# Two of eight C multiplies of a chunk move from VectorE to GpSimd, in a Mamba + MoE kernel

## The chip, the cores and the metric

The kernel runs on one NeuronCore of a Trainium2 chip. The metric is device time in microseconds, from launch to the last store. PE is TensorE, DVE VectorE, ACT ScalarE, POOL GpSimd, SP the engine that issues the DMAs.

## The reference

One layer over `x` of 4 x 256 x 64 x 64: a channel norm, a Mamba block on four groups ("chunks") of 64 channels each with a small MLP, an output projection with batch norm and SiLU, then a mixture of 8 experts with top 2. Cut to the recurrence that the change touches (the rest is projections, norms and the experts):

```
dt = softplus(x_dbl[..., :RK] @ W_dt.T + b_dt)          # RK = 4
a = exp(dt[..., None] * A)                              # 128 channels x 16 states
bx = dt[..., None] * Bm[:, :, None, :] * xc[..., None]
def step(h, inp):
    a_t, b_t, c_t = inp
    h = a_t * h + b_t
    return h, einsum('bdn,bn->bd', h, c_t)              # the C multiply and the sum over 16 states
y = ys + xc * D_par
y = (y * silu(z)) @ W_outp.T                            # then layernorm, fc1, gelu, fc2, skip
```

## The kernel before

Tokens are cut into 32 tiles of T = 512 along the sequence. A **round** `i` works on tile `i`: it goes over four **chunks** c = 0..3, each of 16 **units** u. A unit is 128 of the 2048 (channel, state) rows of a chunk over the 512 tokens; two units make a **pair** j = 0..7. The same round also carries parts of tile i-1 and i-2 (the MLP, the output projection, the experts) and of tile i+1 (its first norm). The rounds are a hardware loop, with the first and the last ones unrolled. Nothing schedules the instructions: each engine has its own list, written out by hand as `for c ... for u ...` with `if u == ...` slots, is run in that order, and waits on counting semaphores (`after(name, i, key)` waits for the event `key` of `name`).

What a pair goes through:
- SP loads dt and dt*x of its rows from a DRAM buffer (`spill`) into one of four slots of `dd`, as soon as the scan of the pair four earlier has freed the slot.
- GpSimd's `drive` (L994) multiplies by the B rows, in place in `dd`: 128x1024.
- ScalarE's `exp` (L604), one per unit, writes a = exp(A dt) into one of four PSUM banks `pa`.
- VectorE's scan (L831), one per unit, runs the recurrence in place in `pa`, from the saved state.
- VectorE's `weight` (L800, 128x1024) multiplies the pair in `pa` by the C rows into the SBUF ring `hy` of 8 units.
- ScalarE's `save` (L599) then copies the last column of both units from `pa` into `state`, and the next `exp` may overwrite the banks.
- TensorE's `reduce(c, k)` (L387) sums pairs 2k and 2k+1 over the states into the PSUM bank `py`. Reduces 0, 1 and 2 stand at units 6, 10 and 14, reduce 3 behind the units.

What feeds the next chunk: at units 1 to 7 VectorE makes xc and the softplus (L918, L853, L921, L856, L861), GpSimd multiplies dt by x (L1017, unit 7), SP writes both to `spill`, loads pair 7 of this chunk, waits for the write, and loads the next chunk's pairs. So the load of pair 0 of chunk c+1 follows unit 7 of chunk c through two transfers. GpSimd's drives run two pairs ahead: at unit 8 pair 6, at unit 10 pair 7, at unit 12 pair 0 of the next chunk, at unit 14 its pair 1.

What stands at the ends of the chunks, behind unit 14's reduce on TensorE:
- chunk 0: fc1 (`yn_s,wf_s`, four products, ScalarE's gelus L731 after them), fc2 (L450), which VectorE adds to `skip_s` (L878) at chunk 1's unit 1, ahead of its next C multiply.
- chunk 1: two of the second matmuls of the experts (`down`, L415), then the variance of the tail's norm (`sq,mean_s`), whose square ScalarE makes (L718).
- chunk 2: experts 0 and 1 (`tn_s,w_s`), reduce 3, fc1, experts 2 and 3, each followed by ScalarE's gelu (L593, L731). ScalarE then goes on to exp (3, 2).
- chunk 3: the last expert's two products (`tn_s,w_s`), which ScalarE evacuates (L588) before it does four gelus (L741) and goes on to exp (0, 2) of the next round.

Of the kernel before, what the change touches and what calls it, by code (L numbers as in the profile page):

```python
# [8 lines left out]
ALU = mybir.AluOpType  # L9
# [71 lines left out]
SLOTS = 4  # L81
AHEAD = 2
_two = [((c, j), 0) for c in range(CH) for j in range(PAIRS)]
_ahead = [((c, j), 0) for c in range(CH) for j in range(PAIRS) if c or j >= AHEAD] + [((0, j), -1) for j in range(AHEAD)]
_exp = [((c, u), 0) for c in range(CH) for u in range(UNITS) if c or u >= 2] + [((0, u), -1) for u in range(2)]
_saved = [((CH - 1, PAIRS - 1), 1)] + [(k, 0) for k, _ in _two[:-1]]
_pairs = [(0, 1), (2, 0)]
# [11 lines left out]
def _ga_lag(c, n):  # L99
# [23 lines left out]

    gd_evac=_gd, weighted=[(e, 2) for e in range(4, 8)], scan=_unit, hc_mul=_two, conv=[((c, k), lag) for c, lag in _prep_in for k in range(KC - 1)],
    yd=_shifted, cap=_prep_in, cap_o=[(0, 1)], sp_err=_prep, sp_round=_prep, xc=_prep, sp_sum=_prep, dt=_prep,
    centred=[(0, 1)], centred_h=[(0, -1)], o=[(0, 1)], x1=[(0, 1)], tn=[(0, 1)], xn=[(0, -1)], topk=[(k, 1) for k in range(TOPK_STEPS)],

    bx=_ahead, yg=_shifted, zs=_prep, dtx=_prep, yn=_pairs, fin=[(0, 1)],

# [60 lines left out]
def build(nc, x, small, wx, wz, wdtl, wdtr, wb, wc, wo, wf1, wf2, wout, w1, w2, b2, router,  # L190
          mean256, mean64, red, iota, sele, ident, spill, out):
    with ExitStack() as ctx:
# [178 lines left out]
        def _(pe):  # L371
# [6 lines left out]
            def one(i):  # L378
                def reduce(c, k):

                    pe.wait_ge(*after("hc_mul", i, (c, 2 * k + 1)))
                    if k == 0:

                        pe.wait_ge(*after("yd", i, (c - 1) % CH))
                    for q in range(4):
                        n = c * UNITS + 4 * k + q
                        ins = mm(py[32 * q:32 * q + 32, :], red_s[:, k, :], hy[:, n % RING, :], start=(k == 0), stop=(k == 3))  # L387
                    ins.then_inc(sem["reduced"], 1)
# [158 lines left out]
        def _(act):  # L547
# [15 lines left out]
            def one(i):  # L563
# [42 lines left out]
                for c in range(CH):  # L606
                    par, late = (c + 1) % 2, on(LATE[c], i)
                    j, cx = i + (1 if c >= 2 else 0), (c + 2) % CH
                    for u in range(UNITS):
# [4 lines left out]
                        if u % 2 == 0 and (c or u) and on(0, i):  # L614
                            was = (c, u // 2 - 1) if u else (c - 1, PAIRS - 1)
                            act.wait_ge(*after("hc_mul", i, was))
                            save(*was, 0)
                            act.wait_ge(*after("saved", i, was))
                        if u + 2 < UNITS:
# [129 lines left out]
        def _(dve):  # L749
# [39 lines left out]
            def one(i):  # L789
# [29 lines left out]
                for c in range(CH):  # L819
                    par, late = (c + 1) % 2, on(LATE[c], i)  # L820
                    for u in range(UNITS):
# [160 lines left out]
        def _(pool):  # L982
# [3 lines left out]
            def one(i):  # L986
                def drive(c, j):
# [107 lines left out]
```

## Time and profile before

| what | value |
|---|---|
| median of 2 runs | 7334.91 us (7332.86 to 7336.96) |
| the profiled execution | 7337.76 us, its span 7336.2 us |
| busy, PE / DVE / ACT / POOL | 5027.8 / 5624.5 / 4139.3 / 3139.9 us |
| DMA queue q1 | 1196.90 MB, 63.4% of 16 engines |
| mean granted TensorE clock | 0.800 |
| C multiplies (DVE) / drives (POOL) | 1024 / 1024 |

Busy time is what an engine spends in instructions; waiting for semaphores and DMA is idle. The rows below come from this one execution, most of them from one round in the middle, about 3000 to 3235 us after the start. In a timeline row the bracket behind an instruction gives the idle time of its engine just before it and what ended it.

### The profile page before, as it was taken

The numbers are of one execution on the slowest core, as the hardware profiler recorded it, in microseconds if no ns is written. First come the engines' busy times: TensorE is split into PE (matmuls) and PEld (weight loads), VectorE is DVE, ScalarE is ACT, GpSimd is POOL, SyncE is SP. The second block draws the span as 40 slices with busy tenths as digits, with TensorE's granted clock in tenths as the row PEclk, the third lists the DMA queues.
The fourth block names the chain that finished last, engine by engine and source line by source line (L and its number), as shares of the span: only waits on it lengthen the run. The fifth ranks groups of instructions, "written<-read, shape, count | busy, mean of one in ns | idle before, by whom it ended". The sixth has DMA issues, their size and how long they took to land. (4 is left out here: it accounts for less than half of the span.)

```text
span 7336.2 us, 61806 instructions
## 1 busy us (share of the span) xinstructions
PE 5027.8 (69%) x12674; PEld 1639.0 (22%) x12674; DVE 5624.5 (77%) x6068; ACT 4139.3 (56%) x7116; POOL 3139.9 (43%) x1508
## 2 busy tenths in 40 slices
PE   3467666767667776676676676766776666667668
PEld 0122222222222222222222222222222222222223
DVE  5778778777887777777777877778778778777783
ACT  4556555555555555555555555555555555555553
POOL 3444444444444444444444444444444444444441
PEclk6678787878778887788877887877878788787779
DMA  6766666666666666766666666666666666666671
GB/s 163 185 176 168 162 171 167 167 165 164 163 174 165 166 161 157 184 159 166 163 164 167 168 167 169 160 156 180 162 169 159 158 177 166 162 167 164 164 180 37
DMA packets 202073, 1200.05 MB, mean 164 GB/s; under 512 B 36272, under 2 KB 37328, under 8 KB 70376
## 3 DMA queue, kind: packets, MB, share of 16 engines
q1 hardware_dynamic: 201704, 1196.90, 63.4%
q14 instruction: 353, 2.89, 0.1%
q8 instruction: 16, 0.26, 0.0%
HBM read 1112.87 MB, written 83.89 MB: 163 GB/s over the span
## 5 line engine op out<-in xcount | busy, mean ns | idle before, releaser
L994 POOL TENSOR_TENSOR dd<-dd,bs 128x1024 f32<-128x1024 f32 x1024 | 2486.2, 2429 | 3061.2 <-DMA dd<-spill 3058.4
L831 DVE TENSOR_TENSOR_SCAN pa<-pa,state,dd 128x512 f32<-128x512 f32 x2048 | 2579.7, 1278 | 927.3 <-ACT pa L604 529.7
L604 ACT ACTIVATE pa<-dd,small_s 128x512 f32<-128x512 f32 x2048 | 1376.0, 684 | 659.8 <-DMA dd<-spill 616.1
L800 DVE TENSOR_TENSOR hy<-pa,cs 128x1024 f32<-128x1024 f32 x1024 | 1247.1, 1218 | 19.0
L395 PE MATMUL ga<-tn_s,w_s 128*128 128x512 f32 x2048 | 1135.9, 699 | 14.2 <-ACT gl L590 5.3
L415 PE MATMUL gd<-hc,w_s 128*128 128x512 f32 x2048 | 1056.6, 647 | 71.2 <-DVE hc L837 71.2
L599 ACT ACTIVATE state<-pa 128x2 f32 (+1 forms) x1024 | 171.9, 168 | 1246.2 <-DVE hy L800 1187.4
L387 PE MATMUL py<-hy,red_s 128*32 128x512 f32 x4096 | 694.6, 758 | 141.0 <-DVE hy L800 141.0
L395 PEld LDWEIGHTS ga<-tn_s,w_s 128*128 128x128 f32 x2048 | 421.6, 219 | 648.5 <-issue 542.3
L415 PEld LDWEIGHTS gd<-hc,w_s 128*128 128x128 f32 x2048 | 400.2, 205 | 706.1 <-issue 586.4
L395 PE MATMUL ga<-sq,mean_s 128*128 128x512 f32 x384 | 280.5, 854 | 399.7 <-ACT sq L718 257.1
L395 PE MATMUL ga<-yn_s,wf_s 128*128 128x512 f32 x512 | 363.3, 849 | 247.5 <-ACT yn_s L581 184.3
L395 PE MATMUL ga<-xs_s,wz_s 128*128 128x512 f32 x256 | 231.3, 1002 | 311.0 <-ACT cs L675 310.6
L1017 POOL TENSOR_TENSOR v<-v,xcs 128x512 f32<-128x512 f32 x128 | 162.2, 1267 | 644.7 <-DVE v L861 644.7
L588 ACT ACTIVATE hc<-ga,small_s 128x512 f32<-128x512 f32 x256 | 174.1, 681 | 278.2 <-PE ga L395 277.8
L395 PE MATMUL ga<-xs_s,wx_s 128*128 128x512 f32 x256 | 181.1, 796 | 215.2 <-ACT bs L673 140.7
L845 DVE SCALAR_TENSOR_TENSOR za<-xh,small_s,za 128x512 f32<-128x512 f32 x384 | 289.4, 754 | 22.2 <-ACT xh L683 13.1
L1009 POOL TENSOR_TENSOR yg_s<-yg_s,zs_s 128x512 f32<-128x512 f32 x128 | 174.0, 1359 | 299.3 <-DVE yg_s L864 299.3
L395 PE MATMUL ga<-xcs,wdt_s 128*128 128x512 f32 x256 | 165.7, 734 | 190.8 <-DVE xcs L918 190.8
L593 ACT ACTIVATE hc<-ga,small_s 128x512 f32<-128x512 f32 x256 | 172.1, 685 | 163.9 <-PE ga L395 163.1
L837 DVE TENSOR_TENSOR hc<-hc,gl 128x1024 f32<-128x1024 f32 x128 | 223.8, 1752 | 40.5 <-ACT hc L741 40.5
L387 PEld LDWEIGHTS py<-hy,red_s 128*32 128x32 f32 x4096 | 89.7, 121 | 672.6 <-issue 394.2
(135 smaller groups left out, 6349.7 us busy)
## 6 DMA issues: line engine op xcount, KB each, us to landing
dd<-spill SPq DMA_DIRECT2D x1024, 768.0 KB, 6.3
dd<-spill SPq DMA_DIRECT2D x1024, 256.0 KB, 9.3
spill<-v SPq DMA_DIRECT2D x128, 512.0 KB
xn_s<-in_x SPq DMA_DIRECT2D x32, 512.0 KB, 14.6
x_s<-in_x SPq DMA_DIRECT2D x32, 512.0 KB, 13.1
out_y<-fin_s SPq DMA_DIRECT2D x64, 256.0 KB, 7.0
w_s<-in_w SPq DMA_DIRECT2D x2, 2048.0 KB
wf_s<-in_wf SPq DMA_DIRECT2D x1, 256.0 KB
```

Of the source, the lines that this page charges most:

```text
L387: ins = mm(py[32 * q:32 * q + 32, :], red_s[:, k, :], hy[:, n % RING, :], start=(k == 0), stop=(k == 3))
L395: ins = mm(bank_[:], w, r, start=(k == 0), stop=(k == len(pieces) - 1))
L415: ins = mm(gd[:], w2_s[:, e, k, m * P:m * P + P], hc[:, e, k, :], start=False, stop=(n == 15))
L588: f(hc[:, e, m, :], y, ACT.Identity, bias=col("moe_b1", 2 * e + m)).then_inc(sem["ga_evac"], 1)
L593: f(hc[:, e, m, :], full(2, ("h", e, m)), ACT.Gelu, bias=col("moe_b1", 2 * e + m)).then_inc(sem["ga_evac"], 1)
L604: f(pa[:, u % 4, :], dd[:, u // 2 % SLOTS, u % 2, 0, :], ACT.Exp, scale=col("A", group(u)[2])).then_inc(sem["exp"], 1)
L800: tt(hy[:, at:at + 2, :], pa[:, 2 * j % 4:2 * j % 4 + 2, :], cs[:, c % 2, :].unsqueeze(1).to_broadcast([P, 2, T]), ALU.mult).then_inc(sem[ ...
L831: nc.vector.tensor_tensor_scan(pa[:, u % 4, :], pa[:, u % 4, :], dd[:, u // 2 % SLOTS, u % 2, 1, :], state_at(i % PER_IMAGE, n), ALU.mult, ...
L837: tt(hc[:, e, :, :], hc[:, e, :, :], w, ALU.mult).then_inc(sem["weighted"], 1)
L845: stt(acc, xh[:, k:k + T], col("conv", k), acc, ALU.mult, ALU.add).then_inc(sem["conv"], 1)
L994: tt(at, at, bs[:, c % 2, :].unsqueeze(1).to_broadcast([P, 2, T]), ALU.mult).then_inc(sem["bx"], 1)
L1009: tt(yg[:, was, :], yg[:, was, :], zs[:, was, :], ALU.mult).then_inc(sem["yg"], 1)
```

## The change

For pairs 1 and 5 of every chunk (`BY_POOL`) the two scans write into the ring `hy` instead of `pa`. VectorE does no C multiply for them and ScalarE no save; ScalarE's next exp there waits for the scan. GpSimd gets, at unit 4 and unit 12 and behind the drive of that slot, a copy of the two end states from `hy` to `state` (event `kept`) and the multiply by the C rows in place in `hy` (event `hc_pool`). TensorE's reduce waits for `hc_mul` or `hc_pool` of each of its two pairs.

```diff
+BY_POOL = (1, 5)
+_by_dve = [(k, lag) for k, lag in _two if k[1] not in BY_POOL]
+_by_pool = [(k, lag) for k, lag in _two if k[1] in BY_POOL]
 ...
-                    pe.wait_ge(*after("hc_mul", i, (c, 2 * k + 1)))
+                    for j in (2 * k, 2 * k + 1):
+                        pe.wait_ge(*after("hc_pool" if j in BY_POOL else "hc_mul", i, (c, j)))
 ...
-                            act.wait_ge(*after("hc_mul", i, was))
-                            save(*was, 0)
-                            act.wait_ge(*after("saved", i, was))
+                            if was[1] in BY_POOL:
+                                act.wait_ge(*after("scan", i, (c, u - 1)))
+                            else:
+                                act.wait_ge(*after("hc_mul", i, was))
+                                save(*was, 0)
+                                act.wait_ge(*after("saved", i, was))
 ...
-                            nc.vector.tensor_tensor_scan(pa[:, u % 4, :], pa[:, u % 4, :], dd[:, u // 2 % SLOTS, u % 2, 1, :],
+                            to = hy[:, n % RING, :] if u // 2 in BY_POOL else pa[:, u % 4, :]
+                            nc.vector.tensor_tensor_scan(to, pa[:, u % 4, :], dd[:, u // 2 % SLOTS, u % 2, 1, :],
 ...
-                        if u % 2 and on(0, i):
+                        if u % 2 and u // 2 not in BY_POOL and on(0, i):
                             weight(c, u // 2)
 ...
+                def weight(c, j):
+
+                    if j == BY_POOL[0]:
+                        pool.wait_ge(*after("ga_evac", i, ((c - 1) % CH, "C"), back=1 if c == 0 else 0))
+                    pool.wait_ge(*after("scan", i, (c, 2 * j + 1)))
+                    at = 2 * j % RING
+                    start = (i % PER_IMAGE + 1) * N_UNITS + c * UNITS + 2 * j
+                    to = state[:, start:start + 2] if isinstance(i, int) else state[:, bass.ds(start, 2)]
+                    nc.gpsimd.tensor_copy(to, hy[:, at:at + 2, T - 1]).then_inc(sem["kept"], 1)
+                    pool.wait_ge(*after("kept", i, (c, j)))
+                    tt(hy[:, at:at + 2, :], hy[:, at:at + 2, :],
+                       cs[:, c % 2, :].unsqueeze(1).to_broadcast([P, 2, T]), ALU.mult).then_inc(sem["hc_pool"], 1)
 ...
                                 drive((c + 1) % CH, j - PAIRS)
+                        if u % 2 == 0 and u // 2 - 1 in BY_POOL and on(0, i):
+                            weight(c, u // 2 - 1)
```

On GpSimd, chunk 2 of the loop from unit 8 on, before. Names behind "waits" are the semaphores: `load0` is the load of chunk 3's pair 0, `ga_evac` its B rows.

```order
L994 TENSOR_TENSOR dd<-dd,bs 128x2x512 [waits load2]
L994 TENSOR_TENSOR dd<-dd,bs 128x2x512 [waits load3]
L991 REGISTER_ALU
L992 REGISTER_ALU [waits ga_evac]
L994 TENSOR_TENSOR dd<-dd,bs 128x2x512 [waits load0]
L1020 ISA [waits tn]
L1021 TENSOR_TENSOR fin_s<-x_s,tn_s 128x1024 [waits stored]
L994 TENSOR_TENSOR dd<-dd,bs 128x2x512 [waits load1]
```

The same place now (L1002 is the drive, L1044 the sum into `fin_s`):

```order
L1002 TENSOR_TENSOR dd<-dd,bs 128x2x512 [waits load2]
L1002 TENSOR_TENSOR dd<-dd,bs 128x2x512 [waits load3]
L999 REGISTER_ALU
L1000 REGISTER_ALU [waits ga_evac]
L1002 TENSOR_TENSOR dd<-dd,bs 128x2x512 [waits load0]
L1008 REGISTER_ALU
L1012 ISA [waits scan]
L1012 COPY state<-hy 128x2
L1013 REGISTER_ALU
L1014 TENSOR_TENSOR hy<-hy,cs 128x1024 [waits kept]
L1043 ISA [waits tn]
L1044 TENSOR_TENSOR fin_s<-x_s,tn_s 128x1024 [waits stored]
```

The copy and the multiply of pair 5 stand behind the next chunk's first drive and its wait for a load, and ahead of the sum and of the second drive.

On TensorE, the end of chunk 2 of the loop before: the variance, the reduce of pairs 4 and 5 (unit 14), then the first expert.

```order
L395 MATMUL ga<-sq,mean_s 128x512 [waits ga_evac]
L381 REGISTER_ALU
L387 MATMUL py<-hy,red_s 32x512 [waits hc_mul]
L387 MATMUL py<-hy,red_s 32x512 x3
L393 REGISTER_ALU
L395 MATMUL ga<-tn_s,w_s 128x512 [waits ga_evac]
L395 MATMUL ga<-tn_s,w_s 128x512
```

The same rows now:

```order
L399 MATMUL ga<-sq,mean_s 128x512 [waits ga_evac]
L385 REGISTER_ALU
L385 REGISTER_ALU [waits hc_mul]
L391 MATMUL py<-hy,red_s 32x512 [waits hc_pool]
L391 MATMUL py<-hy,red_s 32x512 x3
L397 REGISTER_ALU
L399 MATMUL ga<-tn_s,w_s 128x512 [waits ga_evac]
L399 MATMUL ga<-tn_s,w_s 128x512
```

No matmul moved; the reduce waits for GpSimd's multiply as well, and the expert stands behind it as before.

## Rows read from the trace of the kernel before

**Rows 1.** The page, busy us, share of the span and count by engine.
```profile
PE 5027.8 (69%) x12674; PEld 1639.0 (22%) x12674; DVE 5624.5 (77%) x6068; ACT 4139.3 (56%) x7116; POOL 3139.9 (43%) x1508
```

**Rows 2.** Groups by line: busy us, mean ns of one, then idle us before them.
```profile
L994 POOL TENSOR_TENSOR dd<-dd,bs 128x1024 f32<-128x1024 f32 x1024 | 2486.2, 2429 | 3061.2 <-DMA dd<-spill 3058.4
L800 DVE TENSOR_TENSOR hy<-pa,cs 128x1024 f32<-128x1024 f32 x1024 | 1247.1, 1218 | 19.0
...
L1087 POOL MEMSET const-float32-1.0<- 128x1 f32 x1 | 0.1, 98 | 0.0
```

**Rows 3.** Timeline of VectorE at the chunk ends: start us, duration us, instruction.
```profile
3100.96 2.47 DVE L831 TENSOR_TENSOR_SCAN pa<-pa,state,dd 128x512 f32<-128x512 f32 x2 [1.61 <-POOL dd L994]
...
3126.84 1.29 DVE L831 TENSOR_TENSOR_SCAN pa<-pa,state,dd 128x512 f32<-128x512 f32 x1 [13.20 <-ACT pa L604]
...
3183.03 1.28 DVE L831 TENSOR_TENSOR_SCAN pa<-pa,state,dd 128x512 f32<-128x512 f32 x1
...
3234.49 0.69 DVE L878 TENSOR_TENSOR skip_s<-skip_s,gd 128x512 f32<-128x512 f32 x1 [8.09 <-PE gd L450]
```

**Rows 4.** Timeline of GpSimd: the next chunk's first drive, ends of chunks 1, 2, 3, 0.
```profile
3047.73 2.84 POOL L994 TENSOR_TENSOR dd<-dd,bs 128x1024 f32<-128x1024 f32 x1 [1.70 <-DMA dd<-spill]
...
3102.54 2.37 POOL L994 TENSOR_TENSOR dd<-dd,bs 128x1024 f32<-128x1024 f32 x1 [1.80 <-DMA dd<-spill]
...
3166.41 2.36 POOL L994 TENSOR_TENSOR dd<-dd,bs 128x1024 f32<-128x1024 f32 x1 [1.75 <-DMA dd<-spill]
...
3220.71 2.36 POOL L994 TENSOR_TENSOR dd<-dd,bs 128x1024 f32<-128x1024 f32 x1 [1.95 <-DMA dd<-spill]
```

**Rows 5.** Timeline of TensorE, end of chunk 2, from the unit-14 reduce on.
```profile
3102.21 1.93 PE L387 MATMUL py<-hy,red_s 128*32 128x512 f32 x8
3104.07 4.22 PE L395 MATMUL ga<-tn_s,w_s 128*128 128x512 f32 x8
...
3112.76 3.97 PE L395 MATMUL ga<-yn_s,wf_s 128*128 128x512 f32 x8
...
3123.53 1.94 PE L450 MATMUL gd<-gl,wf_s 128*64 128x512 f32 x8
```

**Rows 6.** Timeline of ScalarE at the ends of chunks 2, 3 and 0.
```profile
3123.63 0.69 ACT L593 ACTIVATE hc<-ga,small_s 128x512 f32<-128x512 f32 x1 [1.03 <-PE ga L395]
...
3171.75 0.69 ACT L588 ACTIVATE hc<-ga,small_s 128x512 f32<-128x512 f32 x1 [1.02 <-PE ga L395]
...
3181.65 1.30 ACT L604 ACTIVATE pa<-dd,small_s 128x512 f32<-128x512 f32 x2
...
3225.30 1.26 ACT L731 ACTIVATE gl<-ga,small_s 128x512 f32<-128x512 f32 x2
...
3229.85 0.69 ACT L731 ACTIVATE gl<-ga,small_s 128x512 f32<-128x512 f32 x1 [1.02 <-PE ga L395]
```

**Rows 7.** Timeline of TensorE, ends of chunks 3 and 0.
```profile
3164.21 1.94 PE L387 MATMUL py<-hy,red_s 128*32 128x512 f32 x8
3166.08 5.64 PE L395 MATMUL ga<-tn_s,w_s 128*128 128x512 f32 x8
...
3217.99 3.56 PE L395 MATMUL ga<-yn_s,wf_s 128*128 128x512 f32 x4 [6.19 <-ACT yn_s L581]
...
3230.67 3.68 PE L450 MATMUL gd<-gl,wf_s 128*64 128x512 f32 x8 [0.85 <-ACT gl L731]
```

**Rows 8.** Timeline of TensorE, end of chunk 1.
```profile
3045.26 1.07 PE L387 MATMUL py<-hy,red_s 128*32 128x512 f32 x8
3046.26 1.98 PE L415 MATMUL gd<-hc,w_s 128*128 128x512 f32 x4
3056.79 3.77 PE L395 MATMUL ga<-sq,mean_s 128*128 128x512 f32 x4 [8.55 <-ACT sq L718]
```

**Rows 9.** Timeline of GpSimd and VectorE: one softplus step in two chunks.
```profile
3075.20 0.42 DVE L853 TENSOR_SCALAR za<-ge 128x512 f32<-128x512 f32 x1
...
3136.59 2.35 POOL L994 TENSOR_TENSOR dd<-dd,bs 128x1024 f32<-128x1024 f32 x1 [15.81 <-DMA dd<-spill]
3137.10 2.13 DVE L853 TENSOR_SCALAR za<-ge 128x512 f32<-128x512 f32 x1 [0.58 <-ACT ge L668]
```

More of the change, by code:

```diff
@@ L85 @@
 _exp = [((c, u), 0) for c in range(CH) for u in range(UNITS) if c or u >= 2] + [((0, u), -1) for u in range(2)]
-_saved = [((CH - 1, PAIRS - 1), 1)] + [(k, 0) for k, _ in _two[:-1]]
+_by_dve = [(k, lag) for k, lag in _two if k[1] not in BY_POOL]
+_by_pool = [(k, lag) for k, lag in _two if k[1] in BY_POOL]
+_saved = [((CH - 1, PAIRS - 1), 1)] + _by_dve[:-1]
 _pairs = [(0, 1), (2, 0)]
@@ L122 @@
     xs=[(0, -1)], topk_exp=[(0, 1)], late_gelu=[(e, 1) for e in range(4, 8)],
-    gd_evac=_gd, weighted=[(e, 2) for e in range(4, 8)], scan=_unit, hc_mul=_two, conv=[((c, k), lag) for c, lag in _prep_in for k in range(KC - 1)],
+    gd_evac=_gd, weighted=[(e, 2) for e in range(4, 8)], scan=_unit, hc_mul=_by_dve, conv=[((c, k), lag) for c, lag in _prep_in for k in range(KC - 1)],
     yd=_shifted, cap=_prep_in, cap_o=[(0, 1)], sp_err=_prep, sp_round=_prep, xc=_prep, sp_sum=_prep, dt=_prep,
     centred=[(0, 1)], centred_h=[(0, -1)], o=[(0, 1)], x1=[(0, 1)], tn=[(0, 1)], xn=[(0, -1)], topk=[(k, 1) for k in range(TOPK_STEPS)],
-    bx=_ahead, yg=_shifted, zs=_prep, dtx=_prep, yn=_pairs, fin=[(0, 1)],
+    bx=_ahead, hc_pool=_by_pool, kept=_by_pool, yg=_shifted, zs=_prep, dtx=_prep, yn=_pairs, fin=[(0, 1)],
     xt=[(0, -1)], xr=[(0, 1)], stored=[(0, 2), (1, 2)],
@@ L829, in one @@
                                 tail = (c, u // 2) == (CH - 1, PAIRS - 1)
-                                dve.wait_ge(*after("saved", i, (c, u // 2), back=0 if tail else 1))
-                            nc.vector.tensor_tensor_scan(pa[:, u % 4, :], pa[:, u % 4, :], dd[:, u // 2 % SLOTS, u % 2, 1, :],
+                                dve.wait_ge(*after("kept" if u // 2 in BY_POOL else "saved", i, (c, u // 2), back=0 if tail else 1))
+                            to = hy[:, n % RING, :] if u // 2 in BY_POOL else pa[:, u % 4, :]
+                            nc.vector.tensor_tensor_scan(to, pa[:, u % 4, :], dd[:, u // 2 % SLOTS, u % 2, 1, :],
                                                          state_at(i % PER_IMAGE, n), ALU.mult, ALU.add).then_inc(sem["scan"], 1)
```

## The prediction

> **What bounds the kernel now.** I read the busy shares first. VectorE is the busiest engine, 77% of the span, and GpSimd has the most room, 43% [rows 1]. Among the groups by line, the C multiply is 1024 VectorE instructions of 1.22 us, and GpSimd's drive (the same shape, both operands in SBUF) takes 2.43 us [rows 2]. By these rows alone the change is a trade: 256 of 1024 multiplies, 256 x 1.22 = 312 us, leave the busiest engine.
>
> The timeline of one steady round says where VectorE sets the pace and where it does not. Inside a chunk, between units 2 and 13, its instructions follow each other almost without a gap. At the chunk ends it waits: in chunk 2 the scan of unit 14 waits for a drive on GpSimd, and after chunk 2 the scan (3, 2) waits 13.20 us for an exp on ScalarE; after chunk 0 the sum into skip waits 8.09 us for fc2 on TensorE [rows 3]. So I followed those three ends backwards. After chunk 2, TensorE works from the reduce of its pairs 4 and 5 onward without a gap (reduce, experts, fc1, experts), and ScalarE's gelus follow it at TensorE's pace; the last one waited for TensorE, and exp (3, 2) is queued behind it [rows 5, 6]. After chunk 3 the same: reduce (3, 2), then the last expert's two products, then ScalarE's gelus, then exp (0, 2) [rows 6, 7]. After chunk 0 ScalarE's fc1 gelus are the start, and TensorE paces their second half [rows 6, 7]. In all of them **the reduce at unit 14 stands in TensorE's queue ahead of the work that sets the end.**
>
> **The change part by part.** Times are of the sample round, a loss or gain is per round, and there are 32 rounds that matter.
>
> *Removed from VectorE.* Pairs 1 and 5 save 1.1 us each (1.22 less the overlap of neighbours). Pair 5's saving falls in front of unit 14. In chunk 2 that scan already waits for the drive of pair 7 [rows 3]; chunks 0 and 3 end in the same way there, so the saving only lengthens that wait: nothing. Chunk 1 alone has slack there. Pair 1's saving comes before the softplus of unit 7, from which the spill and the next loads start, and counts in chunks 0, 1 and 2; in chunk 3 it lies ahead of an expert weighing that waits for TensorE anyway. Chunk 1's two are taken up in B below. Left: 2 x 1.1 = 2.2 us.
>
> *Moved to GpSimd.* A copy of two columns, a wait for it, a multiply. The copy's form is not in this trace: its bounds are a one-column fill, 0.1 us, and a whole 128x1024 product, 2.4 us [rows 2]; two columns are nearest to the first, so 0.1. A handoff took 0.14 where the sum into skip waited for fc2 (3230.67 + 3.68, then 3234.49) [rows 3, 7]; two make 0.3, and the multiply takes what a drive takes at these places, 2.35 [rows 4]: 2.7 us together. What counts is where they stand. Pair 1's follow the drive of pair 4, and GpSimd has the wait for the load of pair 5 to do them in. In chunks 0 and 2 the first reduce then comes up to 3 us later, with the B and C projections behind it, whose evacuations ScalarE reaches later still: no cost (were that cover gone, 3 us in each of the two). Pair 5's stand **behind the drive of the next chunk's first pair**, which waits for a load that is issued only after the spill. Queued behind them are the next drives, the final sum and yn's product; who waits for them is TensorE, at the reduce of unit 14, with all that stands behind it.
>
> *C, end of chunk 2.* The drive of (3, 0) starts at 3102.54 and ends at 3104.91 [rows 4]; plus 2.7 is 3107.6. The reduce ran at 3102.21 [rows 5]: 5.4 us later, and the stretch behind it has no gap to give. TensorE would now come to the experts from a pause; they took 4.22 us here, but 5.64 in the same shape after such a pause in chunk 3 [rows 5, 7]: 1.4 more. I take 6.8, the nearer row; bounds 4.3 (5.4 less 1.1) to 7.5.
>
> *D, end of chunk 3.* Drive (0, 0) ends at 3168.77 [rows 4], plus 2.7 is 3171.5, against the reduce at 3164.21: 7.3 later. The last expert's gelu input waited for TensorE then, so ScalarE moves by as much. Exp (0, 2) ended at 3182.30 (half of the two at 3181.65), and its scan began at 3183.03 [rows 3, 6]: 0.7 of slack. 6.6; bounds 5.5 to 7.3.
>
> *A, end of chunk 0.* Drive (1, 0) ends at 3223.07 [rows 4]; the reduce runs at 3225.8 instead of before fc1, whose gelus could begin at 3225.30 [rows 6]. After a pause, reduce 1.9 [rows 5] and the first fc1 product 1.8 (half of 3.56) [rows 7]; if TensorE is then at its full pace (fc1 at 3.97 for four [rows 5], 1.0 each) the last gelu starts at 3233.7 instead of 3229.85, and fc2 takes 1.94 instead of 3.68 [rows 5, 7]: 3.8 - 1.7 = 2.1. If it stays at the slow pace: 7.0. The unbroken stretch after chunk 2 is the nearest row, so 2.1; bounds 1 to 7.
>
> *B, end of chunk 1.* Drive (2, 0) ends at 3050.57 [rows 4], less 1.1, plus 2.7: the reduce at 3052.2, ends by 3054.1, two down products of 1.98 to 3.8 follow, so the variance product starts at 3056 to 3058. Its own input would have come 2.2 us earlier than 3056.79 [rows 8]. It took 3.77 after a pause of 8.55 us; without one, half. From -2.2 to +1.1; I take -0.6.
>
> *E, GpSimd and VectorE at the same SBUF operands.* A 128x512 step of the softplus takes 0.42 us alone and 2.13 when a drive has just begun, ending with it [rows 9]. In chunks 0 and 2 the new multiply of pair 1 runs while units 4 to 7 have five such instructions: I charge one more collision each, 2 x 1.7 = 3.4, less the 2.2 saved: +1.2; bounds -2.2 and +3.4. The Trainium skill ("SBUF — State Buffer", Terms) says that VectorE and GpSimd arbitrate for one port pair by an exclusive lock held for the full instruction, the loser fully blocked; rows 9 agree. A sum without the lock would have -2.2 here. The scan that now writes SBUF reads PSUM and one SBUF operand like the multiply it replaces, whose mean of 1218 ns shows no such waits [rows 2], so I leave its cost unchanged; up to 1.7 us each would be the far end. ScalarE's dropped saves gain nothing: it waits for VectorE at the same places.
>
> Sum: A 2.1, B -0.6, C 6.8, D 6.6, E 1.2 = 16.1 us a round; x 32 = 515. The profiled execution took 7337.8 (span 7336.2), 2.9 over the median of 7334.9, so 7337.8 + 515 = 7853, said as **7850 us**. The low ends give 1 - 2.2 + 4.3 + 5.5 - 2.2 = 6.4, or 7543; the high ends 7 + 1.1 + 7.5 + 7.3 + 3.4 = 26.3, or 8179. Not all ends meet at once: 7580 to 8080.
>
> **The rivals.** *The relief counts.* If TensorE had over 8 us of spare time behind each unit-14 reduce, VectorE would set the pace and 256 x 1.22 = 312 us would go: 7026. For it: VectorE's 77%. Against: the waits of 13.20 and 8.09 us for others at the ends. It decides from the point where the multiply ends before TensorE asks for it. 5%.
>
> *The wait is short.* If the next chunk's first load landed some 8 us earlier, so that the drive did not hold the multiply back, TensorE would wait for nothing new, and only pair 1's savings stayed: 3 x 1.1 x 32 = 106, hence 7232, within 2%. Against: the spill chain is not touched, and rows 4 show each of the four drives waiting for its load. 10%.
>
> *The lock.* Every new multiply holds one VectorE instruction up for 1.7 us on the path: eight a round, 13.6 - 2.2 = 11.4 in place of E's 1.2, so 26.3 a round and 8180. For it: rows 9, and a GpSimd that is busier by a tenth of the span. Against: the scans and C multiplies, most of VectorE's time, are not held up. It is that section of the Trainium skill read at its strictest. 10%.
>
> That the change does not do what it says would need the moved instructions to be missing; the order of the program shows them.
>
> **How the numbers follow.** The forecast has 73%, the three rivals 5, 10 and 10, and 2 are left for the rest. About 2% (147 us) is what a measurement of this kernel can tell from no change. The range 7580 to 8080 lies wholly above it, so slower has the forecast, the lock and part of the rest, 0.84; same 0.10; faster 0.06.
>
> **What would show it.** In the profile after: TensorE's reduce at unit 14 waiting for GpSimd's multiply of hy in every chunk, 5 us and more later against the drive of the next chunk than now; the wait of scan (3, 2) for ScalarE longer by 5 to 8 us, a new wait of as much at the start of chunk 0, and fc2's wait longer; VectorE's busy time lower by about 300 us although the span is longer; softplus steps longer on average. I am wrong if the reduce finds the multiply done, if VectorE's waits at the chunk ends stay as they are, or if the time is lost inside the chunks.

## The result and the profile after

The changed kernel takes **7704.84 us** (7697.7 to 7711.99, 2 runs) against 7334.91 us before: ratio 1.0504, interval 1.0459 to 1.0550, slower by 370 us. The forecast was 7850, its range 7580 to 8080. The profiled execution took 7697.7 us, its span 7696.0.

The busy shares, in the form of [rows 1]:

```profile
PE 4938.6 (64%) x12674; PEld 1634.9 (21%) x12674; DVE 5422.1 (70%) x5812; ACT 4108.1 (53%) x6860; POOL 3769.0 (49%) x2020
```

The groups by line that answer to [rows 2], with the reduce on TensorE and the scans (busy us, mean ns of one, idle us before them and what ended it):

```profile
L1002 POOL TENSOR_TENSOR dd<-dd,bs 128x1024 f32<-128x1024 f32 x1024 | 2441.6, 2386 | 2188.6 <-DMA dd<-spill 2187.7
L839 DVE TENSOR_TENSOR_SCAN pa<-pa,state,dd 128x512 f32<-128x512 f32 x1536 | 1932.8, 1278 | 521.6 <-issue 217.1 <-POOL dd L1002 182.2 <-ACT pa L608 118.1
...
L807 DVE TENSOR_TENSOR hy<-pa,cs 128x1024 f32<-128x1024 f32 x768 | 934.4, 1217 | 18.4 <-PE py L391 3.1
L391 PE MATMUL py<-hy,red_s 128*32 128x512 f32 x4096 | 746.0, 811 | 1337.9 <-POOL hy L1014 1263.2 <-issue 67.4 <-DVE hy L807 6.9
L839 DVE TENSOR_TENSOR_SCAN hy<-pa,state,dd 128x512 f32<-128x512 f32 x512 | 646.6, 1273 | 477.8 <-ACT pa L608 477.6
L1014 POOL TENSOR_TENSOR hy<-hy,cs 128x1024 f32<-128x1024 f32 x256 | 609.2, 2380 | 20.5
```

VectorE does 256 multiplies less and is busy for 202 us less; but TensorE now stands idle for 1263 us in front of the reduce, for GpSimd's multiply. Where that happens is seen on GpSimd's timeline, at the ends of chunks 2, 3 and 0 of one round, as in [rows 4] (start us, duration us, instruction, idle time before it):

```profile
3257.78 2.35 POOL L1002 TENSOR_TENSOR dd<-dd,bs 128x1024 f32<-128x1024 f32 x1 [2.17 <-DMA dd<-spill]
3260.08 0.19 POOL L1012 COPY state<-hy 128x2 f32 x1
3260.34 2.34 POOL L1014 TENSOR_TENSOR hy<-hy,cs 128x1024 f32<-128x1024 f32 x1
...
3327.48 2.35 POOL L1002 TENSOR_TENSOR dd<-dd,bs 128x1024 f32<-128x1024 f32 x1 [2.21 <-DMA dd<-spill]
...
3384.53 2.36 POOL L1002 TENSOR_TENSOR dd<-dd,bs 128x1024 f32<-128x1024 f32 x1 [2.18 <-DMA dd<-spill]
```

and on TensorE's at the same ends, as in [rows 5, 7]:

```profile
3262.74 1.93 PE L391 MATMUL py<-hy,red_s 128*32 128x512 f32 x8 [5.62 <-POOL hy L1014]
3264.61 5.16 PE L399 MATMUL ga<-tn_s,w_s 128*128 128x512 f32 x8
...
3332.44 1.93 PE L391 MATMUL py<-hy,red_s 128*32 128x512 f32 x8 [7.76 <-POOL hy L1014]
3334.31 4.45 PE L399 MATMUL ga<-tn_s,w_s 128*128 128x512 f32 x8
...
3389.49 1.94 PE L391 MATMUL py<-hy,red_s 128*32 128x512 f32 x8 [13.03 <-POOL hy L1014]
3391.36 3.21 PE L399 MATMUL ga<-yn_s,wf_s 128*128 128x512 f32 x4
```

The drive ends at 3260.13, the reduce starts at 3262.74: 2.6 us behind the next chunk's first drive in chunks 0, 2 and 3, and 2.9 in chunk 1 (means over 27 rounds of the loop). Before, it started 12.0, 4.8, 2.8 and 4.7 us ahead of that drive's end (chunks 0 to 3).

VectorE at the same ends, as in [rows 3]:

```profile
3270.83 0.75 DVE L872 SCALAR_TENSOR_TENSOR yg_s<-xcs,small_s,py 128x512 f32<-128x512 f32 x1 [7.73 <-PE py L391]
...
3288.32 1.28 DVE L839 TENSOR_TENSOR_SCAN hy<-pa,state,dd 128x512 f32<-128x512 f32 x1 [14.84 <-ACT pa L608]
...
3342.37 1.23 DVE L845 TENSOR_TENSOR hc<-hc,gl 128x1024 f32<-128x1024 f32 x1 [4.59 <-ACT hc L748]
...
3400.41 0.69 DVE L886 TENSOR_TENSOR skip_s<-skip_s,gd 128x512 f32<-128x512 f32 x1 [4.03 <-PE gd L454]
```

To find where the time came from I cut every round at the starts of scans 0, 2 and 14 of each chunk and at the end of the softplus, and took means over 27 rounds. An end of a chunk runs from its scan 14 to scan 2 of the next chunk. A round went from 225.45 to 236.53 us, 11.08 longer; 11.08 x 32 = 355 of the 360 us between the two spans. By the prediction's own terms, in us a round:

| term | place | forecast | measured |
|---|---|---|---|
| A | end of chunk 0, to scan 2 of chunk 1 | +2.1 | +3.1 |
| B | chunk 1 and its end | -0.6 | -0.6 |
| C | end of chunk 2 | +6.8 | +6.0 |
| D | end of chunk 3 | +6.6 | +4.3 |
| E | scan 2 to the softplus, chunks 0, 2, 3 | +1.2 | +1.6 |
| none | softplus to scan 14, chunks 0, 2, 3 | 0 | -3.4 |
| sum | | 16.1 | 11.1 |

The last line was not foreseen. In that stretch scan 14 waits for the drive of pair 7, and that for its load (in the sample round's chunk 3 for the exp on ScalarE, which waits for the same load). From the issue of this load to its drive it took 14.1, 12.4, 13.6 and 13.4 us before (chunks 0 to 3), and 12.7, 12.4, 12.4 and 12.4 after. The load of pair 6 could have been in its way; the experiments say otherwise.

### The profile page after: what moved, and what is told of

The parts are those of the page before. It is cut to its first block and busy times, and to the rows that moved or that the text cites. A ratio compares the mean times of both kernels' runs of the same rounds, so it can differ in the third digit from the quotient of the medians.

```text
span 7696.0 us, 62682 instructions
## 1 busy us (share of the span) xinstructions
PE 4938.6 (64%) x12674; PEld 1634.9 (21%) x12674; DVE 5422.1 (70%) x5812; ACT 4108.1 (53%) x6860; POOL 3769.0 (49%) x2020
## 5 line engine op out<-in xcount | busy, mean ns | idle before, releaser
L1002 POOL TENSOR_TENSOR dd<-dd,bs 128x1024 f32<-128x1024 f32 x1024 | 2441.6, 2386 | 2188.6 <-DMA dd<-spill 2187.7
L839 DVE TENSOR_TENSOR_SCAN pa<-pa,state,dd 128x512 f32<-128x512 f32 x1536 | 1932.8, 1278 | 521.6 <-issue 217.1
L391 PE MATMUL py<-hy,red_s 128*32 128x512 f32 x4096 | 746.0, 811 | 1337.9 <-POOL hy L1014 1263.2
L419 PE MATMUL gd<-hc,w_s 128*128 128x512 f32 x2048 | 1086.4, 666 | 99.6 <-DVE hc L845 99.6
L839 DVE TENSOR_TENSOR_SCAN hy<-pa,state,dd 128x512 f32<-128x512 f32 x512 | 646.6, 1273 | 477.8 <-ACT pa L608 477.6
L807 DVE TENSOR_TENSOR hy<-pa,cs 128x1024 f32<-128x1024 f32 x768 | 934.4, 1217 | 18.4 <-PE py L391 3.1
L1014 POOL TENSOR_TENSOR hy<-hy,cs 128x1024 f32<-128x1024 f32 x256 | 609.2, 2380 | 20.5
L603 ACT ACTIVATE state<-pa 128x2 f32 (+1 forms) x768 | 128.7, 168 | 916.0 <-DVE hy L807 914.7
L872 DVE SCALAR_TENSOR_TENSOR yg_s<-xcs,small_s,py 128x512 f32<-128x512 f32 x128 | 94.2, 736 | 446.3 <-PE py L391 446.3
L738 ACT ACTIVATE gl<-ga,small_s 128x512 f32<-128x512 f32 x256 | 176.1, 688 | 232.8 <-PE ga L399 232.7
## 6 DMA issues: line engine op xcount, KB each, us to landing
xn_s<-in_x SPq DMA_DIRECT2D x32, 512.0 KB, 13.5
```

The source lines that it names most:

```text
L419: ins = mm(gd[:], w2_s[:, e, k, m * P:m * P + P], hc[:, e, k, :], start=False, stop=(n == 15))
L738: f(gl[:, hh, m, :], full(c, ("F", hh, m)), ACT.Gelu, bias=col("b_fc1", m)).then_inc(sem["ga_evac"], 1)
L807: tt(hy[:, at:at + 2, :], pa[:, 2 * j % 4:2 * j % 4 + 2, :], cs[:, c % 2, :].unsqueeze(1).to_broadcast([P, 2, T]), ALU.mult).then_inc(sem[ ...
L839: nc.vector.tensor_tensor_scan(to, pa[:, u % 4, :], dd[:, u // 2 % SLOTS, u % 2, 1, :], state_at(i % PER_IMAGE, n), ALU.mult, ALU.add).the ...
L1014: tt(hy[:, at:at + 2, :], hy[:, at:at + 2, :], cs[:, c % 2, :].unsqueeze(1).to_broadcast([P, 2, T]), ALU.mult).then_inc(sem["hc_pool"], 1)
```

## The experiments

The theory (queue): the loss is GpSimd's multiply of pair 5 standing behind a drive that waits for a load, with TensorE's reduce waiting for it. The rival (lock): GpSimd's multiplies hold VectorE up wherever they stand. A step of VectorE that takes longer beside work of GpSimd is called a collision here. For the unforeseen gain a second pair: it comes from the change's own work (the loads' order, less to do on VectorE), or from the traffic that fetches the program. The ratios are to the kernel before, run on the same chip.

| kernel | us | ratio, interval |
|---|---|---|
| pair 5 at unit 10 | 7294.83 | 0.9938 (0.9922 to 0.9955) |
| pair 1 alone | 7238.36 | 0.9857 (0.9840 to 0.9873) |
| pair 5 alone | 7745.02 | 1.0545 (1.0527 to 1.0562) |
| pair 5 at unit 10, two columns | 7110.59 | 0.9673 (0.9655 to 0.9692) |
| pair 5 ahead of the drive | 7212.37 | 0.9827 (0.9810 to 0.9845) |
| pairs 1 and 2 | 7438.37 | 1.0145 (1.0128 to 1.0162) |
| before, longer ScalarE program | 7337.47 | 1.0007 (0.9997 to 1.0017) |
| before, longer TensorE program | 7342.97 | 1.0013 (1.0003 to 1.0022) |
| pair 5 alone, ahead of the drive | 7289.44 | 0.9939 (0.9922 to 0.9955) |
| before, longer VectorE program | 7223.84 | 0.9847 (0.9830 to 0.9863) |
| before, longer GpSimd program | 7333.95 | 0.9997 (0.9987 to 1.0008) |
| after, VectorE program as long as before | 7782.01 | 1.0604 (1.0586 to 1.0622) |

### Pair 5 one slot earlier

```diff
                     for u in range(UNITS):
+                        if u == 10 and on(0, i):
+                            weight(c, 5)
                         if u % 2 == 0:
...
-                        if u % 2 == 0 and u // 2 - 1 in BY_POOL and on(0, i):
-                            weight(c, u // 2 - 1)
+                        if u == 4 and on(0, i):
+                            weight(c, 1)
```

> GpSimd's copy and multiply of pair 5 move one slot up: to unit 10, ahead of the drive of pair 7, so that they no longer stand behind the drive of the next chunk's first pair. Pair 1's stay as changed; every engine has the same instructions and as many. Queue theory (the loss is that the multiply of pair 5 stands behind a drive that waits for a load, and TensorE's unit-14 reduce waits for it): the reduce finds the multiply done, the waits at the ends of chunks 0, 2 and 3 go (A 2.9, C 5.9, D 4.2 us a round in the changed kernel's trace, 13.0 x 32 = 416 us), and the time is about 7290 us (7200 to 7350). Rival, the lock (the loss is that GpSimd's multiplies hold VectorE up, wherever they stand): the same number of multiplies beside the same VectorE work, so the time stays above 7600. Second rival, load (GpSimd has too much to do in a chunk): the drive of pair 7 comes 2.5 us later and scan 14 with it, so 2.5 x 3 x 32 = 240 of the 416 come back, 7530.

It took 7294.83 us, 410 less than the changed kernel with every instruction still there; the whole loss had been 370. TensorE at the end of chunk 2:

```profile
3097.55 1.94 PE L391 MATMUL py<-hy,red_s 128*32 128x512 f32 x8
3099.42 4.64 PE L399 MATMUL ga<-tn_s,w_s 128*128 128x512 f32 x8
```

The reduce has no wait in front of it. The loss was the place in GpSimd's queue: with the same multiplies beside the same VectorE work, neither the lock nor a GpSimd with too much to do accounts for it.

### One pair alone

```diff
-BY_POOL = (1, 5)
+BY_POOL = (1,)
```

> Pair 1 alone goes to GpSimd; pair 5 is as in the kernel before. Queue theory: no new wait at the unit-14 reduce, so nothing of the loss; pair 1's saving and what follows from it stay, 7270 us (7200 to 7350). Rival, the lock: each multiply on GpSimd costs the same wherever it stands, so half of the loss of 370 us stays, about 7520 us.

> Pair 5 alone goes to GpSimd, in the slot of the change; pair 1 is as in the kernel before. Queue theory: the whole loss and no saving of pair 1, 7750 us (7690 to 7820), and the unit-14 reduce ends its wait 2.6 us after the next chunk's first drive, as in the changed kernel. Rival, the lock: half of the loss, about 7520 us.

Pair 1 alone took 7238.36, pair 5 alone (`BY_POOL = (5,)`) 7745.02 us, and its reduce starts 2.6 to 3.3 us behind the next chunk's first drive: the whole loss sits with pair 5, as the queue theory had it. The run with pair 5 alone also shows that the load of pair 6 is not what held pair 7 up: in chunk 0 it is issued 7.9 us ahead of the softplus's end, as before (7.8), yet the drive of pair 7 starts 12.6 us behind its load and not 14.1.

### The multiplies cut to two columns

On the kernel with pair 5 at unit 10. This kernel leaves out the C multiply of pairs 1 and 5 but for two columns of each unit, so only its time counts.

```diff
-                    tt(hy[:, at:at + 2, :], hy[:, at:at + 2, :],
-                       cs[:, c % 2, :].unsqueeze(1).to_broadcast([P, 2, T]), ALU.mult).then_inc(sem["hc_pool"], 1)
+                    tt(hy[:, at:at + 2, 0:2], hy[:, at:at + 2, 0:2],
+                       cs[:, c % 2, 0:2].unsqueeze(1).to_broadcast([P, 2, 2]), ALU.mult).then_inc(sem["hc_pool"], 1)
```

> The kernel with pair 5's multiply ahead of the drive of pair 7, and both of GpSimd's new multiplies cut to 2 columns of each unit (the C multiply of pairs 1 and 5 is left out but for these columns); waits, copies and order stay. Its difference to the kernel with the full multiplies is what the multiplies themselves cost, by holding VectorE up or by filling GpSimd. Queue theory, with the collisions read in the changed kernel (1 to 2 us a round where pair 1's multiply meets the softplus): 30 to 70 us below that kernel. Rival, the lock at its strictest (eight collisions of 1.7 us a round on the path): 300 us and more below it.

7110.59 us, 184 below the kernel with pair 5 at unit 10, or 5.8 us a round: more than the 30 to 70 I expected, less than 300. The lock costs something, and the groups by line say where. With full multiplies:

```profile
L839 DVE TENSOR_TENSOR_SCAN pa<-pa,state,dd 128x512 f32<-128x512 f32 x1536 | 1930.0, 1277 | 456.9 <-issue 216.4 <-POOL dd L1002 130.3 <-ACT pa L608 107.0
...
L861 DVE TENSOR_SCALAR za<-ge 128x512 f32<-128x512 f32 x128 | 202.2, 1580 | 80.0 <-ACT ge L675 79.9
L893 DVE TENSOR_TENSOR gl<-gl 128x1024 f32<-128x1024 f32 x32 | 104.4, 3262 | 16.3 <-ACT gl L713 16.3
L915 DVE TENSOR_TENSOR xn_s<-xn_s,rs 128x512 f32<-128x512 f32 x64 | 89.6, 1438 | 6.1 <-ACT rs L577 6.1
```

With two columns:

```profile
L839 DVE TENSOR_TENSOR_SCAN pa<-pa,state,dd 128x512 f32<-128x512 f32 x1536 | 1932.6, 1278 | 525.3 <-issue 222.1 <-POOL dd L1002 177.8 <-ACT pa L608 119.2
...
L861 DVE TENSOR_SCALAR za<-ge 128x512 f32<-128x512 f32 x128 | 105.2, 822 | 93.7 <-ACT ge L675 93.7
...
L915 DVE TENSOR_TENSOR xn_s<-xn_s,rs 128x512 f32<-128x512 f32 x64 | 41.0, 680 | 6.3 <-ACT rs L577 6.2
L893 DVE TENSOR_TENSOR gl<-gl 128x1024 f32<-128x1024 f32 x32 | 39.5, 1234 | 16.3 <-ACT gl L713 16.3
```

Three groups with all operands in SBUF are 97, 65 and 49 us longer beside the full multiplies; the scans into PSUM, which read PSUM and one SBUF operand besides the saved state, are not (1277 and 1278 ns). The Trainium skill ("SBUF — State Buffer", the section on SBUF's two separate sides) says that of VectorE's instructions those with two SBUF inputs (against GpSimd work that reads SBUF, as here) or in a two-port mode compete with GpSimd for the shared port pair. The two groups with two SBUF inputs (L893, L915) and the scans agree; whether L861, with one input, runs in such a mode is not shown by these rows.

### Pair 5 in the same slot, ahead of the drive

As the first kernel of this section, with `u == 12` in place of `u == 10`.

> The changed kernel with pair 5's copy and multiply in the same slot (unit 12), but ahead of the drive of the next chunk's first pair instead of behind it. Queue theory: they then start when the drive of pair 7 is done, the reduce at unit 14 comes about 1.6 us before the end of the next chunk's first drive instead of 2.6 us after it, 4.2 us earlier a chunk end; against the kernel with the multiply at unit 10 it is still later by 1 us after chunk 2, 2 to 3 after chunk 3, 0 to 1 after chunk 0, so about 4 us a round or 130 us: 7420 us (7300 to 7500). Rival, the lock: the same multiplies beside the same VectorE work, 7700.

7212.37 us, below the 7300 to 7500 that I expected. The order did what it should on GpSimd and TensorE. GpSimd:

```profile
3054.26 2.42 POOL L1002 TENSOR_TENSOR dd<-dd,bs 128x1024 f32<-128x1024 f32 x1 [10.88 <-DMA dd<-spill]
3056.63 0.18 POOL L1012 COPY state<-hy 128x2 f32 x1
3056.89 2.34 POOL L1014 TENSOR_TENSOR hy<-hy,cs 128x1024 f32<-128x1024 f32 x1
3059.19 2.37 POOL L1002 TENSOR_TENSOR dd<-dd,bs 128x1024 f32<-128x1024 f32 x1
```

TensorE:

```profile
3059.28 1.93 PE L391 MATMUL py<-hy,red_s 128*32 128x512 f32 x8 [1.13 <-POOL hy L1014]
```

The reduce still waits, 2.3 us ahead of the drive's end. Against the kernel with unit 10, the ends of chunks 2 and 3 are longer by 2.9 and 1.4 us, as the queue theory has it. What I missed is that at unit 10 the multiply meets VectorE's norm steps in chunk 1 (22.9 us from softplus to scan 14, here 18.5; `gl`, `xn_s` and `x_s` are 4.3 us longer together there), and here it meets none in that stretch. The forecast of 7420 left these collisions out.

### Pairs 1 and 2

```diff
-BY_POOL = (1, 5)
+BY_POOL = (1, 2)
...
+                                if u // 2 == 2:
+                                    dve.wait_ge(*after("reduced", i, ((c - 1) % CH, 3), back=1 if c == 0 else 0))
```

> Pairs 1 and 2 go to GpSimd instead of 1 and 5, so that both savings lie ahead of the softplus and neither multiply behind a drive that waits for a load of the next chunk. Two more waits on VectorE keep the ring free. Queue theory: no loss at the chunk ends; what pair 2's saving gives (1.1 us in chunks 0, 1 and 2) and what one more collision with a softplus step takes (1.3 to 1.8 us in chunks 0 and 2, as read between the kernels with full and with short multiplies) about cancel: 7240 us (7180 to 7300), as with pair 1 alone. If the relief counted in full, 128 x 1.22 = 156 us less than with pair 1 alone: 7080. Rival, the lock at its strictest, four more collisions of 1.7 us a round: 7450.

7438.37 us, outside the 7180 to 7300 of the queue theory and at the price that I had put on the lock at its strictest (7450). The busy shares of pair 1 alone:

```profile
PE 5017.5 (69%) x12674; PEld 1643.5 (23%) x12674; DVE 5563.5 (77%) x5940; ACT 4116.2 (57%) x6988; POOL 3456.7 (48%) x1764
```

of pairs 1 and 2:

```profile
PE 4998.0 (67%) x12674; PEld 1638.8 (22%) x12674; DVE 5711.2 (77%) x5812; ACT 4091.2 (55%) x6860; POOL 3841.6 (52%) x2020
```

VectorE has 128 multiplies less (156 us) and is busy 148 us longer. In all chunks the stretch from scan 2 to the softplus is longer than with pair 1 alone (0.6, 1.6, 0.8, 0.3 us), and in chunk 1 the norm steps (`xn_s`) collide again: 1.37 to 3.52 us for two of them. The two new waits are no cause: no scan of VectorE waits for TensorE in this run. So behind no waiting drive a multiply on GpSimd can still cost more than it saves, by the steps that it meets.

### Pair 5 alone, ahead of the drive

The kernel with pair 5 in the same slot ahead of the drive, with `BY_POOL = (5,)` and pair 1 left on VectorE.

> Pair 5 alone goes to GpSimd, at unit 12 but ahead of the drive of the next chunk's first pair; pair 1 is as in the kernel before. Collision reading (in the kernel with pairs 1 and 5 and this order, the stretch from scan 2 to the end of the softplus takes 1.0, 0.8, 0.3 and -0.3 us longer by chunk than with short multiplies): without pair 1's multiply these 1.8 us a round go, and pair 1's saving of 1.1 us in chunk 1 goes too, so 0.7 x 32 = 20 us below 7212: 7190 us (7120 to 7260). Reading that the relief of pair 1 counts in full (1.1 us in three chunks): 3.3 x 32 = 106 us above 7212, about 7320. Rival, the lock everywhere: half way to the changed kernel, 7500.

7289.44 us: 77 us more than with pair 1 moved as well, where I expected 20 less. The collisions did not go with pair 1's multiply: in chunk 0 a softplus step now meets other work of GpSimd (2.08 us, 0.41 in the kernel before), and three expert weighings are 1.2 us longer together than in the kernel before. With pair 1 moved as well, other steps there were hit for the same sum (8.7 and 8.8 us for these weighings and two softplus steps), so the stretch is longer by just the multiply of 1.2 us that VectorE has again: here the relief counted. I read this as the phase of the two engines deciding which instruction collides, with every edit moving the phase; that is argued, not shown. The drive of pair 7 is late again in chunks 0 and 1 (13.3 and 13.1 us).

### Longer programs for ScalarE, TensorE and GpSimd

For ScalarE, three waits that are over long before, at each save (in the trace 93 instructions more in a round of the loop):

```diff
                             act.wait_ge(*after("hc_mul", i, was))
+                            act.wait_ge(*after("scan", i, (was[0], 2 * was[1] + 1)))
+                            act.wait_ge(*after("scan", i, (was[0], 2 * was[1])))
+                            act.wait_ge(*bx_after(i, *was))
```

> The kernel before with two more instructions on ScalarE at each save (62 a round): waits for the scans and the drive of the same pair, which are long over, so no work and no order changes, only the length of the program. Fetch theory: the DMA queue that carries instructions puts an 8 KB packet beside the load of pair 7; where it comes 9 to 11.6 us behind that load's issue, the drive of pair 7 starts 13.0 to 14.2 us after the issue, and 12.3 to 12.7 otherwise. In the kernel before it does so in chunks 0, 2 and 3 (14.1, 12.4, 13.6, 13.4 us by chunk). A longer program moves the packets: the drives follow them, chunk by chunk, and the time moves with the sum of their delays, by at most 1.7 + 1.2 + 1.0 us a round, 125 us down to 7215, or up by 40. Rival, the load of pair 6 still in the queue: nothing that it depends on changes, the four delays stay, and the time stays at 7340.

For TensorE, the same kind of waits ahead of each reduce; for GpSimd, ahead of the drives of pairs 4 to 7.

> The kernel before with more waits on TensorE at each reduce, for scans and drives that are over before the C multiply it waits for anyway (some 80 instructions a round): no work and no order changes, only the length of TensorE's program. Fetch theory: as for the longer ScalarE program, the instruction packets move, and each chunk's drive of pair 7 starts 13.0 to 14.2 us after its load's issue where a packet comes 9 to 11.6 us behind the issue, 12.3 to 12.7 us otherwise; time between 7215 and 7380. Rival, the load of pair 6: the delays stay 14.1, 12.4, 13.6, 13.4 us and the time 7340.

> The kernel before with more waits on GpSimd ahead of the drives of pairs 4 to 7 (for a scan and an exp that are over before the load it waits for anyway), 23 instructions a round: no work and no order changes, only the length of GpSimd's program. Fetch theory, if the packets beside the load of pair 7 are GpSimd's: they move or go, and the delays from that load's issue to its drive change from 14.1, 12.4, 13.6, 13.4 us; in the changed kernel, where GpSimd's program is longer by 51, they were 12.4 to 12.7. Time 7215 to 7380. If the packets are VectorE's or SyncE's: the delays stay, 7340.

All three stay within 0.2% of the kernel before, and so do, within 0.2 us, the four delays (14.2, 12.4, 13.6, 13.4 us). DMA queue q14 carries packets of the kind "instruction", 8 KB each, twelve in a round. Those beside the load of pair 7 in chunks 0, 2 and 3 keep their places (9.8 to 9.9, 11.5 and 11.8 us behind the load's issue). With the longer ScalarE program others moved: two that lay 17 and 84 us behind the round's first scan came to 46 and 99. By themselves these runs tell only whose packets those beside the load are not.

### A longer program for VectorE

```diff
+                        if u == 13 and on(0, i):
+                            for k in range(8):
+                                nc.vector.tensor_copy(spare[:, c, k:k + 1], iota_s[:, 0, 0:1])
```

> The kernel before with eight one-column copies on VectorE behind unit 13 of every chunk (32 a round, into a spare tile), where it waits for the drive of pair 7 in chunks 0, 2 and 3: no other work changes, VectorE's program is longer by 32 instructions a round. Fetch theory, if the packets that come beside the load of pair 7 are VectorE's: they move, the delays from that load's issue to its drive change from 14.1, 12.4, 13.6, 13.4 us by chunk, each by where its packet now lies (13.0 to 14.2 us with a packet 9 to 12 us behind the issue, 12.3 to 12.7 otherwise), and the time moves with them, 7215 to 7390. If the packets are GpSimd's or SyncE's: the four delays stay, 7340.

7223.84 us: 32 idle copies a round more, and **111 us faster**. In the kernel before, chunk 3 of the sample round, SyncE's issues (the load of pair 7 heads the second row):

```profile
3148.29 0.56 SPq L350 DMA_DIRECT2D spill<-v  x1
3148.97 13.72 SPq L338 DMA_DIRECT2D dd<-spill  x8
```

The drive of pair 7 on GpSimd:

```profile
3162.32 2.34 POOL L994 TENSOR_TENSOR dd<-dd,bs 128x1024 f32<-128x1024 f32 x1 [11.74 <-DMA dd<-spill]
```

The DMA queues 9 to 13 us behind the load's issue (queue and kind, packets, MB, share of 16 engines):

```profile
q1 hardware_dynamic: 96, 0.70, 59.5%
q14 instruction: 1, 0.01, 0.5%
```

With the longer VectorE program, in the same chunk of its round, SyncE's issues:

```profile
3111.22 0.56 SPq L351 DMA_DIRECT2D spill<-v  x1
3111.90 18.12 SPq L339 DMA_DIRECT2D dd<-spill  x9
```

The drive of pair 7:

```profile
3124.42 2.36 POOL L998 TENSOR_TENSOR dd<-dd,bs 128x1024 f32<-128x1024 f32 x1 [10.92 <-DMA dd<-spill]
```

The DMA queues, again 9 to 13 us behind the issue:

```profile
q1 hardware_dynamic: 95, 0.68, 57.5%
```

Before, an instruction packet travels in that window, and the drive starts 13.35 us behind the load's issue; with the longer program there is none, and it takes 12.52. All delays are now 12.3 to 12.5 us. So the packets beside the load are VectorE's program being fetched in the loop: of the four engines whose programs were made longer, only VectorE's moves them. Over all kernels, with means over 27 rounds: where one starts 8.8 to 11.6 us behind the load's issue the delay is 13.1 to 14.3 us; with none, or one before 8 us, 12.3 to 12.7; with one at 8.1, in chunk 0 with pairs 1 and 2, 13.0. At 11.8 us it goes both ways: 13.3 to 13.5 in chunk 3 of the kernel before and of those with longer ScalarE, TensorE and GpSimd programs, 12.5 to 12.6 in one chunk each of three other kernels. The place counts within one kernel too, round by round: with pair 5 alone ahead of the drive, in chunk 0, the delay is 13.5 to 14.0 us in the 20 rounds with the packet at 11.2 to 11.6, and 12.4 to 12.7 in the 7 with it at 11.7 to 11.9.

### After, with VectorE's program as long as before

```diff
+                        if u == 13 and on(0, i):
+                            for k in range(2 if isinstance(i, int) else 4):
+                                nc.vector.tensor_copy(spare[:, c, k:k + 1], iota_s[:, 0, 0:1])
```

> The changed kernel with one-column copies on VectorE behind unit 13 of every chunk (four in the loop, two in the unrolled rounds, into a spare tile), so that VectorE's program has as many instructions as in the kernel before: 448 in the loop and 542 ahead of it. No other work changes. Fetch theory: the packets come back beside the load of pair 7 in chunks 0, 2 and 3, the drive of pair 7 starts 13.3 to 14.2 us after that load's issue there (12.4 to 12.7 in the changed kernel), and the time rises by the 3.4 us a round that the changed kernel had gained between the softplus and scan 14: 7705 + 109 = 7815 us (7760 to 7860), what the change costs with the program's length held. If that gain came from the change's own work (a shorter queue of loads, less VectorE work): 7705.

7782.01 us, 77 over the changed kernel, where I expected 110. In chunks 0 and 2 the packets are back at 10.1 and 11.5 us and the delays at 13.7 and 13.6; in chunk 3 it comes at 11.8, and the delay stays 12.5. Of the 3.4 us a round, 2.1 come back in the stretch from the softplus to scan 14, and next to nothing in chunk 3. SyncE's row of the load of pair 7 in chunk 0:

```profile
3163.36 13.92 SPq L342 DMA_DIRECT2D dd<-spill  x8
```

The drive of pair 7 there, 13.86 us later:

```profile
3177.22 2.35 POOL L1006 TENSOR_TENSOR dd<-dd,bs 128x1024 f32<-128x1024 f32 x1 [11.04 <-DMA dd<-spill]
```

The instruction queue 9 to 13 us behind the issue:

```profile
q14 instruction: 1, 0.01, 0.5%
```

## Why the prediction was right, and where it was not

**The place and the sign were right.** The reduce at unit 14 waits for GpSimd's multiply in every chunk, 2.6 us behind the next chunk's first drive (2.7 in the working: copy 0.19, multiply 2.34, two short handoffs). Moving the same instructions ahead of such a drive takes 410 to 490 us away. With no packet in a bad place on either side, the changed kernel against the kernel before with the longer VectorE program, it costs 7705 - 7224 = 481 us; the sum had said 515. A was off by +1.0 us a round (32 us) and D by -2.3 (74 us), so part of this nearness is luck. Of the rivals, the short wait is out (the reduce waits everywhere), the relief too; the lock exists, but it is no part of the 410 us that the order alone gives back.

**C** was right within its bounds, 6.0 for 6.8: the reduce came 5.4 later as worked out, but the experts after the pause took 5.16 and not 5.64. Behind that term stands TensorE's granted clock: over these products it was 0.87 of full speed before and 0.71 after in the sample rounds.

**D was over-sized**, 4.3 for 6.6 and below its low end of 5.5. The reduce is 7.3 later, but the products took 4.45 instead of 5.64 us [rows 7], although a pause of 7.76 us now stands in front: TensorE was at the lower of its two clock levels (1.2 GHz) until 3170.0 us before, through most of them, and after it was at 2.4 GHz from 3335.8 on, so that the mean granted share was 0.65 and 0.83. And ScalarE had 1.9 us of its own there that I counted as fixed. Its row before:

```profile
3181.35 0.17 ACT L599 ACTIVATE state<-pa 128x2 f32 x1 [1.91 <-issue]
```

and after:

```profile
3346.49 0.17 ACT L603 ACTIVATE state<-pa 128x2 f32 x1
```

After, ScalarE has waited 5.84 us for TensorE a little earlier, and that pause at the loop's top is not there; why is not shown. 1.2 + 1.9 = 3.1 us came off where the working took off 0.7.

**A** was under-sized by 1.0, within its bounds. In the sample round fc2 ends 2.1 us later against the drive, just as worked out; as a mean over the rounds it is 2.5, and the rest comes from the drive (0.2 later) and from VectorE behind fc2 (0.4). The forecast that fc2's wait would grow was wrong: it fell from 8.09 to 4.03 us, since VectorE now waits in front of it, for the reduce's `py`. Likewise after chunk 2, where the wait has two parts now (7.73 for `py` and 14.84 for ScalarE, before 1.76 and 13.20), 7.6 us more together.

**B** came out at its size by luck, from other parts: inside chunk 1 it gained 3.5 us, a C multiply of 1.2 and a collision of 2.15 with the norm (`xn_s`) that went away, and it lost 2.9 at the end, of them 2.4 in a collision of `tn_s<-x_s,rs` there (two steps, 2.08 us before, 4.45 after).

**E** was near, 1.6 for 1.2, but by luck. The whole collision cost is larger than two places: 5.8 us a round where pair 5 stands at unit 10. And the saving that I set against it is smaller: with multiplies of two columns, where the multiplies hardly collide, the time is 113 us below the kernel with the longer VectorE program, 3.5 us a round, while 312 us of work are gone from VectorE. VectorE's busy time fell by 202 us, not by the 300 that I gave as a sign; its other instructions are 110 us longer together, `tn_s<-x_s,rs` and the softplus step `za<-ge` most (67 and 37 us).

**The failed step** is "pair 5's saving falls in front of unit 14 ... nothing" and with it the silence on that stretch: 3.4 us a round came off there, some 109 us of the 145 that the forecast was too high. What the runs show in place of "nothing" is that VectorE's loop has 16 instructions fewer, that the fetch of its program so moved away from the load of pair 7, and that the drive of pair 7 came earlier. It is not the saved work: with the work saved and VectorE's program as long as before, 77 us are lost again. That the delay goes with the packets is shown by moving them, and round by round within one kernel. How one packet of 8 KB, 0.46 us long on average, holds the load up by over 1 us is not settled, nor why one at 11.8 us goes with a late drive in chunk 3 of the kernel before and with none in others; for that chunk, 0.9 of the 3.4 us, the cause stays open.

The fastest full kernel here, pair 5 ahead of the drive, beats the kernel before by 1.7%; but 1.5% are had from 32 idle copies, so almost nothing of it is left for the relief of VectorE, net of the collisions.

## What to carry to other kernels

Before work goes to an idle engine, ask what it is queued behind there and who waits for it: here the same 256 multiplies cost 481 us behind a drive that waits for a load, and between nothing and 70 us ahead of it (7212 and 7295 us against 7224, the kernel before without a late packet). In this kernel work for GpSimd is cheap beside VectorE's PSUM steps (a scan takes 1277 ns with it and 1278 without) and dear beside steps with two SBUF inputs (3262 ns with it and 1234 without), and which of them it meets moved with the edits tried here. When a change alters the number of instructions in a loop, compare with a kernel of the same length before a gain of 1 to 2% is put down to the work.

## What was not expected of the hardware

The program is fetched again in every round, and its packets count. The page's row of the instruction queue before (packets, MB, share):

```profile
q14 instruction: 353, 2.89, 0.1%
```

and after:

```profile
q14 instruction: 299, 2.45, 0.1%
```

54 packets fewer, two a round. VectorE's loop is 16 instructions shorter, and so is ScalarE's; with VectorE's as long as before, one of the two is back (326 packets). 0.1% of the DMA time went with 1.0 to 1.5% of the kernel's time, by its place. A scan that writes SBUF takes as long as one that writes PSUM (1273 and 1278 ns); a two-column copy on GpSimd takes 0.19 us in the rows shown (0.31 as a mean, as one in seven takes longer).
